# Three layer norms applied on VectorE instead of ScalarE, with a new order of the image loop

## The chip, the cores and the metric

The kernel runs on one core of a Trainium2 chip. The core has engines that run side by side, each through its own list of instructions: TensorE (PE in the profile: matrix products, with its weight loads as PEld), VectorE (DVE), ScalarE (ACT), GpSimd (POOL), and SyncE (SP), which here only issues DMA transfers. They share SBUF (on-chip memory of 128 partitions) and wait for each other by semaphores; TensorE writes into PSUM, a second, small memory of 8 banks. The metric is the device time of one execution in microseconds.

## The reference, cut to what matters

Eight images of 256 channels and 16 x 16 positions pass through two blocks. The first block (windowed attention in two branches, a convolution, a batch norm) ends in an MLP on tokens; the second block is causal attention with rotary positions and then a mixture of 8 experts, of which 2 count for a token. Three layer norms over the 256 channels of a token lie in that part:

```
out = feat + relu(batchnorm(y))                 # y: the first block's convolution
t = tokens(out)                                 # [8, 256 tokens, 256 channels]
t = t + fc2(gelu(fc1(layernorm(t) * n3_w + n3_b)))          # norm 1: MLP
t = t + attention(layernorm(t)) @ w_out                     # norm 2: QKV, 16 heads of 16
for e in range(8):                                          # norm 3: MOE
    out += combine[:, e] * (layernorm(t) @ expert_w[e].T)
# layernorm(v) = (v - mean(v)) / sqrt(var(v) + 1e-5)
```

A product in float32 is made of three in float16: the operands are split into a high part (a rounded copy) and a low part (the rest).

## The kernel before, in words

Three stages run one after another: `prepare` (weights), `windows` (the first block up to its convolution, 378 us of the profiled span) and `images` (418 us), in which all of the change lies. In `images` a token matrix of one image is two tiles of 128 tokens by 256 channels.

A list, the same for all engines, sets the order in `images`: `image_order()` (line 168) lays the steps of `MLP_SLOT` (line 152) and `IMAGE_SLOT` (line 156) on a time axis and sorts them. A step ("expert", 1, 3) in turn c means: step `expert`, for image c - 1, part 3. Every engine walks through the list and runs its own function of that name, if it has one; so each engine's queue has that order, and an instruction that waits holds up all behind it on its engine.

- The MLP loop takes one image per turn: `load` (ACT relu, DVE adds it to the loaded input), `tokens` (PE transposes, ACT copies to `t1`, DVE statistics, POOL deviation), `mlp_normalise`, `mlp_channels` (PE transposes the normalised tile, ACT applies weight and bias and makes the high part), `mlp_low` (DVE low part), `widen` (PE 24 matmuls, ACT gelu and high part, POOL low part `hl`), `narrow` (PE 24 matmuls, DVE adds into `z`), `statistics` of norm 2. `mlp_base` (POOL) adds a bias to `t1`; IN_MLP = 4 buffers hold `t1`.
- The image loop, in what is called a slot here, works on five images at once. In slot c: image c attends in four groups of heads (`attend` PE and ACT exp; `split` ACT high part `e2h`, POOL low part `e2l`; `weigh` PE and DVE), image c + 1 finds the maxima of its scores (`maxima` 0 to 11: PE writes one PSUM bank, DVE reduces it, and the next one needs the bank back), image c + 2 makes its queries and keys (`rotate`, `stack` with a trip through DRAM on SP's queue, `values`), image c + 3 takes norm 2 (`qkv_normalise`, `qkv_channels`, `qkv_low`), and image c - 1 ends: `out_project` (PE; DVE makes `t3`), `moe_statistics` (DVE, POOL), norm 3, `norm_channels` (PE transposes, ACT high part), `logits` (DVE low part, PE, a chain of small DVE operations for the gate), `expert` 0 to 7 (PE 12 matmuls each, DVE accumulates), `store` (SP).
- The first images are filled in beside the MLP loop, from turn FILL_FROM on, each over FILL_SLOT turns. All later slots come after it (FILL_END only has to be large enough).

A norm has three parts. DVE takes mean and variance of each token (`statistics`, lines 1255 to 1266). POOL makes 1/sqrt(var + eps) as `rstd`, and with two more small operations `centre` = -mean * rstd (`deviation`, lines 1198 to 1213). ACT applies `x * rstd + centre` to the two tiles, one instruction each (line 1094), and PE transposes the result (line 913).

## Time and profile before

| | us |
|---|---|
| median of 3 runs (range) | 797.91 (797.61 to 798.17) |
| the profiled execution's own time | 798.17 |
| its span, first to last instruction | 796.4 |
| `prepare` and `windows` | 378 |
| `images`: fill, up to the first `attend` | 111.0 |
| `images`: slot 0 | 35.0 |
| `images`: slots 1 to 4, each | 35.8 to 36.1 |
| `images`: slots 5, 6, 7, 8 | 37.3, 37.2, 29.5, 24.6 |

A slot is counted from the start of its `out_project` on PE to that of the next. PE is the busiest engine. The mean granted clock of TensorE is 0.906 of full speed: stretches of it are at 0.50, that is 1.2 instead of 2.4 GHz. Each row of the windows view gives, after the stretch and its length, the busy time of PE, PEld, DVE, ACT and POOL with the instructions counted, the granted clock, the DMA share and GB/s.

### The profile page before, as it was taken

What the parts mean: (1) busy time and instruction counts of PE and PEld (TensorE: products, weight loads), DVE (VectorE), ACT (ScalarE), POOL (GpSimd) and SP (SyncE); (2) the same over time, 40 slices, a digit from 0 to 9 for tenths busy, and PEclk for the clock granted to TensorE, in tenths of its full rate; (3) what the DMA queues carried; (4) which work ended last, traced back from release to release, by engine and by line L of the source; (5) the groups of instructions that cost most, each with busy time, mean ns of one, the idle gap of its engine ahead of it and who ended that gap; (6) DMA issues with size and microseconds to landing.
All of it is one profiled execution on the core that took longest, in us unless ns stands there. A gap on an engine that the chain in (4) does not pass through costs nothing.

```text
span 796.4 us, 20147 instructions
## 1 busy us (share of the span) xinstructions
PE 639.5 (80%) x8800; PEld 538.0 (68%) x8800; DVE 498.0 (63%) x1102; ACT 328.0 (41%) x510; POOL 208.4 (26%) x193
## 2 busy tenths in 40 slices
PE   5355797979797979687479576899999899989776
PEld 5345576868686868665368465678787787868665
DVE  2267678687878787821445353558677776847455
ACT  3134343443435343400697514453536355342420
POOL 0100000000000000000468542635446373633330
PEclk8575899999999999898599798889999999989898
DMA  5120301010101000000112403213140413220000
...
DMA packets 28263, 29.76 MB, mean 37 GB/s; under 512 B 1936, under 2 KB 22544, under 8 KB 28048
## 3 DMA queue, kind: packets, MB, share of 16 engines
...
q14 instruction: 18, 0.15, 0.1%
...
## 4 chain that ended last, share of the span: by engine, by line
PE 31%; DVE 7%; ACT 5%; POOL 3%; DMA 3%; issue 2%; SPq 1%; DVEq 0%; POOLq 0%; ACTq 0%
PE ps L214 17%; PE ps L1050 3%; PE ps L1002 3%; DMA ks<-rope_scratch 2%; PE ps L1028 2%; DVE mx L1318 2%; PE ps L1031 2%; POOL hl L1224 1%; PE ps L1034 1%; PE ps L1005 1%; PE ps L913 1%; ACT wide L1138 1%; DVE acc L1408 1%; SPq L897 1%; DVE st L1260 1%
## 5 line engine op out<-in xcount | busy, mean ns | idle before, releaser
L1238 POOL TENSOR_TENSOR e2l<-prob,e2h 128x1536 f16<-128x1536 f32 x32 | 98.7, 3103 | 18.5 <-ACT e2h L1173 18.5
L214 PE MATMUL ps<-secondh,ch_moe 128*128 128x256 f16 (+1 forms) x320 | 82.6, 266 | 3.3 <-DVE cl_moe L1271 3.0
L214 PE MATMUL ps<-yh,wconvh 128*128 128x256 f16 x288 | 80.7, 280 | 3.3 <-DVE yl L755 3.3
L214 PE MATMUL ps<-secondh,cl_moe 128*128 128x256 f16 (+1 forms) x320 | 82.7, 265 | 0.0
L1318 DVE TENSOR_REDUCE mx<-ps 128x2 f32<-128x512 f32 (+1 forms) x96 | 65.4, 682 | 27.1 <-PE ps L1005 27.1
L214 PE MATMUL ps<-secondl,ch_moe 128*128 128x256 f16 (+1 forms) x320 | 82.4, 264 | 0.0
L214 PE MATMUL ps<-yh,wconvl 128*128 128x256 f16 x288 | 80.9, 281 | 0.0
L214 PE MATMUL ps<-yl,wconvh 128*128 128x256 f16 x288 | 80.5, 280 | 0.0
L635 POOL TENSOR_TENSOR rstd<-mv,eps 128x4 f32<-128x4 f32 x8 | 1.6, 201 | 265.7 <-DVE mv L660 265.7
L1167 ACT ACTIVATE prob<-ps 128x1536 f32<-128x1536 f32 x32 | 46.5, 1452 | 54.3 <-PE ps L1034 54.3
L1408 DVE SCALAR_TENSOR_TENSOR acc<-ps,gate,acc 128x256 f32<-128x256 f32 x112 | 49.0, 479 | 21.7 <-PE ps L214 21.7
L1002 PE MATMUL ps<-ks,qs 80*128 80x128 f16 (+1 forms) x256 | 38.5, 254 | 22.8 <-DVE mx L1318 17.7
L1173 ACT ACTIVATE e2h<-prob 128x1536 f16<-128x1536 f32 x32 | 47.2, 1477 | 5.1 <-PE ps L1050 4.1
L1002 PEld LDWEIGHTS ps<-ks,qs 80*128 80x128 f16 x256 | 18.7, 99 | 36.2 <-DVE mx L1318 27.6
L587 ACT ACTIVATE prob<-prob 128x1024 f32<-128x1024 f32 x16 | 16.9, 1058 | 61.8 <-DVE prob L708 61.2
L1028 PE MATMUL ps<-qs,ks 80*128 80x256 f16 (+1 forms) x256 | 40.0, 261 | 2.3 <-DVE shift L1339 1.4
L494 PE MATMUL ps<-cst,prob 128*128 128x128 f32 x128 | 21.2, 328 | 24.0 <-ACT prob L587 24.0
L1031 PE MATMUL ps<-shift,headb 128*128 128x256 bf16 (+1 forms) x256 | 40.1, 261 | 0.0
L609 ACT ACTIVATE z<-ps,vec 128x256 f32<-128x256 f32 x16 | 7.6, 475 | 76.7 <-PE ps L214 76.7
L1202 POOL TENSOR_TENSOR rstd<-mv,eps 128x2 f32<-128x2 f32 x24 | 4.7, 197 | 128.8 <-DVE mv L1265 128.8
L214 PEld LDWEIGHTS ps<-secondh,ch_moe 128*128 128x128 f16 x320 | 31.2, 99 | 8.9 <-DVE cl_moe L1271 3.8
L494 PEld LDWEIGHTS ps<-cst,prob 128*128 128x128 f32 x128 | 18.2, 172 | 28.2 <-issue 27.2
...
## 6 DMA issues: line engine op xcount, KB each, us to landing
...
```

Source lines behind the costliest of these rows:

```text
L214: last = nc.tensor.matmul(out_ap, lhs[x], rhs[w], start=done == 0, stop=done == n - 1)
L494: last = nc.tensor.transpose(psum[p][:, c0:c0 + P], prob[:, c0:c0 + P], ident)
L587: nc.scalar.activation(e, e, ACT.Exp).then_inc(exp_done[p], 1)
L1002: nc.tensor.matmul(to[:, m * keys:(m + 1) * keys], qs[p][:, gr * GH + h, q0:q0 + P], ks[p][:, gr * GH + h, 0:keys], start=m == 0, stop=False)
L1028: nc.tensor.matmul(to[:, n * width:(n + 1) * width], ks[p][:, gr * GH + h, k0:k0 + P], qs[p][:, gr * GH + h, q0:TOK], start=n == 0, stop=F ...
L1031: nc.tensor.matmul(to[:, n * width:(n + 1) * width], headb[:, gr * GH + h, :], shift[p][:, q0:TOK], start=False, stop=False)
L1050: last = nc.tensor.matmul(bank(0, 3)[:, c0:c0 + w], e[n % 2][:, e0:e0 + P], v[c % 3][:, kt, gr * GH + h, 0:w], start=(kt, m) == (0, 0), st ...
L1167: nc.scalar.activation(prob[n % 2][:], bank(0, 0, 3), ACT.Exp, scale=SOFTMAX_SCALE).then_inc(exp2, 1)
L1173: nc.scalar.activation(eh[n % 2][:], prob[n % 2][:], ACT.Copy).then_inc(e2_hi, 1)
L1238: nc.gpsimd.tensor_tensor(el[n % 2][:], prob[n % 2][:], eh[n % 2][:], ALU.subtract).then_inc(e2_lo, 1)
L1318: nc.vector.tensor_reduce(mx[c % 2][:, q0 // P, h0:h0 + len(heads)], bank(1, 1).rearrange("p (h m) -> p h m", m=keys), op=ALU.max, axis=AX ...
L1408: nc.vector.scalar_tensor_tensor(acc[c % 2][:, t, :], back_bank(e)[:, t * C:(t + 1) * C], gate[:, t, e:e + 1], (t3 if e == 0 else acc[c % ...
```

## The change

The three `normalise` steps move from ACT to DVE, as one `scalar_tensor_tensor` per tile, (x - mean) * rstd, with `rstd` spread over the 256 channels as second tensor. The POOL operations that made `centre`, their buffers and semaphores go; POOL's step keeps two operations. `moe_normalise` becomes part of the DVE step `norm_channels`. `MLP_SLOT`, `IMAGE_SLOT` and the three constants get new values. No other step's body changes.

```diff
--- before.py
+++ after.py
@@ -150,19 +150,19 @@
 MLP, QKV, MOE = range(3)
 IN_MLP = 4
 MLP_SLOT = [
-    ("load", 0), ("widen", 4), ("mlp_normalise", 2), ("mlp_base", 2), ("mlp_low", 3), ("narrow", 5),
+    ("widen", 4), ("mlp_low", 3), ("narrow", 5), ("mlp_normalise", 2), ("load", 0), ("mlp_base", 4),
     ("statistics", 5), ("tokens", 1), ("mlp_channels", 2)]
-FILL_FROM, FILL_SLOT, FILL_END = 4.25, 3.0, 30.75
+FILL_FROM, FILL_SLOT, FILL_END = 4.0, 3.0, 25.25
 IMAGE_SLOT = [
-    ("out_project", 1), ("store", 2), ("moe_statistics", 1), ("split", 0, 0), ("maxima", -1, 0), ("attend", 0,
-    1), ("maxima", -1, 1), ("maxima", -1, 2), ("moe_normalise", 1), ("rotate", -2, 0), ("split", 0, 1),
-    ("maxima", -1, 3), ("norm_channels", 1), ("attend", 0, 2), ("logits", 1), ("rotate", -2, 1), ("expert", 1,
-    0), ("attend", 0, 3), ("stack", -2), ("maxima", -1, 4), ("weigh", 0, 0), ("expert", 1, 1), ("rotated_low",
-    -2), ("maxima", -1, 5), ("split", 0, 2), ("expert", 1, 2), ("weigh", 0, 1), ("maxima", -1, 6), ("expert", 1,
-    3), ("maxima", -1, 7), ("split", 0, 3), ("expert", 1, 4), ("maxima", -1, 8), ("values", -2), ("maxima", -1,
-    9), ("weigh", 0, 2), ("expert", 1, 5), ("maxima", -1, 10), ("expert", 1, 6), ("maxima", -1, 11),
-    ("qkv_normalise", -3), ("expert", 1, 7), ("weigh", 0, 3), ("out_channels", 0), ("shifts", -1),
-    ("shift_rows", -1), ("out_split", 0), ("qkv_channels", -3), ("attend", -1, 0), ("qkv_low", -3)]
+    ("out_project", 1), ("moe_statistics", 1), ("split", 0, 0), ("qkv_low", -2), ("attend", 0, 1), ("maxima",
+    -1, 0), ("norm_channels", 1), ("maxima", -1, 1), ("attend", 0, 2), ("logits", 1), ("expert", 1, 0),
+    ("split", 0, 1), ("weigh", 0, 0), ("maxima", -1, 2), ("rotate", -2, 0), ("split", 0, 2), ("attend", 0, 3),
+    ("maxima", -1, 3), ("expert", 1, 1), ("maxima", -1, 4), ("rotate", -2, 1), ("expert", 1, 2), ("maxima", -1,
+    5), ("stack", -2), ("rotated_low", -2), ("expert", 1, 3), ("maxima", -1, 6), ("expert", 1, 4), ("maxima",
+    -1, 7), ("weigh", 0, 1), ("maxima", -1, 8), ("expert", 1, 5), ("qkv_normalise", -3), ("maxima", -1, 9),
+    ("weigh", 0, 2), ("maxima", -1, 10), ("store", 2), ("expert", 1, 6), ("split", 0, 3), ("expert", 1, 7),
+    ("maxima", -1, 11), ("weigh", 0, 3), ("out_channels", 0), ("shifts", -1), ("shift_rows", -1), ("values",
+    -2), ("out_split", 0), ("attend", -1, 0), ("qkv_channels", -3)]
 
 
 def image_order():
@@ -811,8 +811,6 @@
         st = [one(f"st2{m}", [P, 2, 6]) for m in range(3)]
         mv = [one(f"mv2{m}", [P, B, 2, 2]) for m in range(3)]
         rstd = [one(f"rstd2{m}", [P, B, 2]) for m in range(3)]
-        centre = [one(f"centre{m}", [P, B, 2]) for m in range(3)]
-        minus = one("minus", [P, 2])
         ch = {MLP: pair("ch_mlp", [P, HALVES, TOK], f16), QKV: [one("ch_qkv", [P, HALVES, TOK], f16)] * 2,
               MOE: [one("ch_moe", [P, HALVES, TOK], f16)] * 2}
         cl = {MLP: pair("cl_mlp", [P, HALVES, TOK], f16), QKV: [one("cl_qkv", [P, HALVES, TOK], f16)] * 2,
@@ -839,8 +837,7 @@
         bn = one("bn", [P, HALVES, 6])
 
         xc_loaded, spilled, stacked, stored = (sems(n) for n in ("xc_loaded", "spilled", "stacked", "stored"))
-        ln = {n: [sem(f"ln_{n}{m}_") for m in range(3)] for n in ("stats", "mv", "eps", "rstd", "minus", "centre", "norm",
-                                                               "tr")}
+        ln = {n: [sem(f"ln_{n}{m}_") for m in range(3)] for n in ("stats", "mv", "eps", "rstd", "norm", "tr")}
         (relu_done, t0_done, t0_tr, t1_done, fc2_base, affine2, mlp_hi, mlp_lo, fc1_done, gelu_done, hid_hi, hid_lo,
          fc2_done, t2_done, n2_hi, n2_lo, qk2_done, v2_done, v2_hi, v2_lo, rope_a, rope_b, rot_done,
          rot_hi, rot_lo, scores2, max2, mx_step, shift_tr, shift_done, weights2, exp2, e2_hi, e2_lo, pv2, recip2, o2_done, o2_tr, o2_hi, o2_lo,
@@ -1088,25 +1085,6 @@
             def high_part(m, src, done):
                 nc.scalar.activation(flat(ch[m][0]), src, ACT.Copy).then_inc(done, 1)
 
-            def normalise(c, m, src):
-                act.wait_ge(ln["centre"][m], c + 1)
-                for t in range(TILES):
-                    last = nc.scalar.activation(tn[m][c % 2][:, t, :], src[:, t, :], ACT.Identity,
-                                                scale=rstd[m][:, c, t:t + 1], bias=centre[m][:, c, t:t + 1])
-                last.then_inc(ln["norm"][m], 1)
-
-            def mlp_normalise(c):
-                freed(act, ln["tr"][MLP], c - 1)
-                normalise(c, MLP, t1[c % IN_MLP])
-
-            def qkv_normalise(c):
-                freed(act, ln["tr"][QKV], c)
-                normalise(c, QKV, tokens_of(c))
-
-            def moe_normalise(c):
-                freed(act, ln["tr"][MOE], c)
-                normalise(c, MOE, t3)
-
             def load(c):
 
                 freed(act, t0_done, c - 1)
@@ -1188,7 +1166,6 @@
 
             act.wait_ge(bn_step, 8)
             run({"load": load, "tokens": tokens, "mlp_channels": mlp_channels, "widen": widen,
-                 "mlp_normalise": mlp_normalise, "qkv_normalise": qkv_normalise, "moe_normalise": moe_normalise,
                  "qkv_channels": qkv_channels, "stack": stack, "values": values, "attend": attend,
                  "split": split, "out_channels": out_channels, "norm_channels": norm_channels,
                  "logits": gate_logits})
@@ -1204,12 +1181,6 @@
                     pool.wait_ge(ln["eps"][m], c + 1)
                     nc.gpsimd.tensor_tensor(rstd[m][:, c, :], rstd[m][:, c, :], half[:, 0:2], ALU.pow)\
                         .then_inc(ln["rstd"][m], 1)
-                    nc.gpsimd.tensor_tensor(centre[m][:, c, :], mv[m][:, c, :, 0], minus[:], ALU.mult)\
-                        .then_inc(ln["minus"][m], 1)
-                    pool.wait_ge(ln["rstd"][m], c + 1)
-                    pool.wait_ge(ln["minus"][m], c + 1)
-                    nc.gpsimd.tensor_tensor(centre[m][:, c, :], centre[m][:, c, :], rstd[m][:, c, :], ALU.mult)\
-                        .then_inc(ln["centre"][m], 1)
                 return step
 
             def mlp_base(c):
@@ -1239,12 +1210,11 @@
 
             nc.gpsimd.memset(half[:], -0.5).then_inc(half_set, 1)
             nc.gpsimd.memset(eps[:], EPS).then_inc(half_set, 1)
-            nc.gpsimd.memset(minus[:], -1.0).then_inc(half_set, 1)
             for n in range(3):
                 nc.gpsimd.memset(vh[n][:], 1.0).then_inc(ones_set, 1)
             for p in R2:
                 nc.gpsimd.memset(shift[p][:], 0.0).then_inc(shift_set, 1)
-            pool.wait_ge(half_set, 3)
+            pool.wait_ge(half_set, 2)
             pool.wait_ge(bn_step, 3)
             nc.gpsimd.tensor_tensor(bn[:, :, 2], bn[:, :, 2], half[:, 0:2], ALU.pow).then_inc(bn_step, 1)
             run({"tokens": deviation(MLP), "mlp_base": mlp_base, "widen": widen, "statistics": deviation(QKV),
@@ -1266,6 +1236,14 @@
                     last.then_inc(ln["mv"][m], 1)
                 return step
 
+            def normalise(c, m, src):
+                dve.wait_ge(ln["rstd"][m], c + 1)
+                for t in range(TILES):
+                    last = nc.vector.scalar_tensor_tensor(tn[m][c % 2][:, t, :], src[:, t, :], mv[m][:, c, t, 0:1],
+                                                          rstd[m][:, c, t:t + 1].to_broadcast([P, C]),
+                                                          ALU.subtract, ALU.mult)
+                last.then_inc(ln["norm"][m], 1)
+
             def low_part(c, m, src, high_done, done):
                 dve.wait_ge(high_done, c + 1)
                 nc.vector.tensor_tensor(flat(cl[m][0]), src, flat(ch[m][0]), ALU.subtract).then_inc(done, 1)
@@ -1274,6 +1252,10 @@
                 dve.wait_ge(xc_loaded[c % 2], (c // 2 + 1) * 16)
                 dve.wait_ge(relu_done, c * 2 + 2)
                 nc.vector.tensor_tensor(xc[c % 2][:], xc[c % 2][:], relu[c % 2][:], ALU.add).then_inc(t0_done, 1)
+
+            def mlp_normalise(c):
+                freed(dve, ln["tr"][MLP], c - 1)
+                normalise(c, MLP, t1[c % IN_MLP])
 
             def mlp_low(c):
                 freed(dve, fc1_done, (c - 1) * 2)
@@ -1287,6 +1269,10 @@
                 dve.wait_ge(fc2_done, c + 1)
                 nc.vector.scalar_tensor_tensor(tokens_of(c), bank(c % 2, 2).rearrange("p (t c) -> p t c", t=TILES),
                                                1.0 / S, t1[c % IN_MLP][:], ALU.mult, ALU.add).then_inc(t2_done, 1)
+
+            def qkv_normalise(c):
+                freed(dve, ln["tr"][QKV], c)
+                normalise(c, QKV, tokens_of(c))
 
             def qkv_low(c):
                 low_part(c, QKV, bank(1, 0), n2_hi, n2_lo)
@@ -1362,6 +1348,9 @@
                 dve.wait_ge(out_done, c + 1)
                 nc.vector.scalar_tensor_tensor(t3[:], back_bank(1).rearrange("p (t c) -> p t c", t=TILES),
                                                1.0 / (S * S), tokens_of(c), ALU.mult, ALU.add).then_inc(t3_done, 1)
+
+            def norm_channels(c):
+                normalise(c, MOE, t3)
 
             def gate_logits(c):
 
@@ -1421,12 +1410,13 @@
             nc.vector.tensor_tensor(bn[:, :, 5], bn[:, :, 0], bn[:, :, 3], ALU.mult).then_inc(bn_step, 1)
             dve.wait_ge(bn_step, 6)
             nc.vector.tensor_tensor(bn[:, :, 4], col("bnb", 0, 2), bn[:, :, 5], ALU.subtract).then_inc(bn_step, 2)
-            run({"load": load, "tokens": statistics(MLP, lambda c: t1[c % IN_MLP], t1_done),
+            run({"load": load, "tokens": statistics(MLP, lambda c: t1[c % IN_MLP], t1_done), "mlp_normalise": mlp_normalise,
                  "mlp_low": mlp_low, "narrow": narrow, "statistics": statistics(QKV, tokens_of, t2_done),
-                 "qkv_low": qkv_low,
+                 "qkv_normalise": qkv_normalise, "qkv_low": qkv_low,
                  "rotate": rotate, "values": values, "maxima": maxima, "shifts": shifts, "shift_rows": shift_rows,
                  "weigh": weigh, "out_split": out_split, "out_project": out_project,
-                 "moe_statistics": statistics(MOE, lambda c: t3, t3_done), "logits": gate_logits, "expert": expert})
+                 "moe_statistics": statistics(MOE, lambda c: t3, t3_done), "norm_channels": norm_channels,
+                 "logits": gate_logits, "expert": expert})
 
 
 def constants():
```

Worked out, the order around norm 3 in slot c becomes: `out_project`, `moe_statistics`, `split` 0, `qkv_low`, `attend` 1, `maxima` 0, `norm_channels`, `maxima` 1, `attend` 2, `logits`. Before it was: `out_project`, `moe_statistics`, `split` 0, `maxima` 0, `attend` 1, `maxima` 1, `maxima` 2, `moe_normalise`, `rotate` 0, `split` 1, `maxima` 3, `norm_channels`, `attend` 2, `logits`. Norm 2 of image c + 3 lies between `expert` 5 and `maxima` 9.

## Rows read from the trace of the kernel before

**Rows 1.** The page of the profile: PE's share, and the granted clock in 40 slices.

```profile
PE 639.5 (80%) x8800; PEld 538.0 (68%) x8800; DVE 498.0 (63%) x1102; ACT 328.0 (41%) x510; POOL 208.4 (26%) x193
...
PEclk8575899999999999898599798889999999989898
```

**Rows 2.** Windows: fill, slot 0, slots 2, 5, 6, 7, 8; columns as above.

```profile
378.00:489.00 111.00, 76.94 (x578) 61.78 (x578) 51.72 (x127) 62.03 (x118) 60.29 (x88) 0.83 0.25 50
489.00:524.03 35.03, 28.70 (x330) 22.07 (x331) 16.11 (x34) 17.22 (x16) 16.87 (x7) 0.81 0.27 43
...
559.95:595.76 35.81, 33.77 (x436) 28.68 (x435) 26.66 (x67) 17.14 (x18) 18.01 (x10) 1.00 0.28 46
...
667.73:705.05 37.32, 34.83 (x431) 29.22 (x430) 26.00 (x66) 15.56 (x15) 18.00 (x10) 0.96 0.27 46
705.05:742.27 37.22, 32.85 (x395) 26.68 (x394) 22.93 (x59) 13.79 (x13) 13.57 (x8) 0.91 0.03 9
742.27:771.79 29.52, 24.44 (x331) 20.98 (x330) 14.79 (x43) 13.91 (x13) 13.54 (x8) 0.93 0.03 10
771.79:796.40 24.61, 15.00 (x124) 12.14 (x124) 11.77 (x34) 1.90 (x4) 1.25 (x4) 0.86 0.03 11
```

**Rows 3.** Timeline of PE, slot 3: start, length, instruction, idle before and its releaser.

```profile
593.98 0.39 PE L1028 MATMUL ps<-qs,ks 80*128 80x256 f16 x2
...
601.09 0.39 PE L1002 MATMUL ps<-ks,qs 80*128 80x256 f16 x2 [0.79 <-DVE mx L1318]
...
601.43 0.27 PE L214 MATMUL ps<-ch_qkv,secondh 128*128 128x256 f16 x1
601.54 0.27 PE L214 MATMUL ps<-ch_qkv,secondl 128*128 128x256 f16 x1
```

**Rows 4.** Timeline of DVE, slots 2 and 3.

```profile
577.26 0.87 DVE L1408 SCALAR_TENSOR_TENSOR acc<-ps,gate,acc 128x256 f32<-128x256 f32 x2 [0.72 <-PE ps L214]
...
597.34 0.69 DVE L1363 SCALAR_TENSOR_TENSOR t<-ps,z 128x512 f32<-128x512 f32 x1 [2.08 <-PE ps L214]
598.07 0.75 DVE L1260 BATCH_NORM_STATS2 st<-t 128x6 f32<-128x256 f32 x2
```

**Rows 5.** Timelines of POOL and ACT, start of slot 3.

```profile
599.52 0.71 POOL L1205 TENSOR_TENSOR rstd<-rstd,half 128x2 f32<-128x2 f32 x1
600.20 0.20 POOL L1207 TENSOR_TENSOR centre<-mv,minus 128x2 f32<-128x2 f32 x1
...
600.69 6.16 POOL L1238 TENSOR_TENSOR e2l<-prob,e2h 128x1536 f16<-128x1536 f32 x2
...
597.56 1.48 ACT L1173 ACTIVATE e2h<-prob 128x1536 f16<-128x1536 f32 x1
600.90 1.08 ACT L1094 ACTIVATE tn_moe<-t,centre,rstd 128x256 f32<-128x256 f32 x2
```

**Rows 6.** Timelines of DVE and POOL in the fill; then line 1384: ns min/median/max.

```profile
431.92 2.17 DVE L1281 TENSOR_TENSOR cl_mlp<-wide,ch_mlp 128x512 f16<-128x512 f32 x1
...
431.41 2.13 POOL L1224 TENSOR_TENSOR hl<-wide,hh 128x1024 f16<-128x1024 f32 x1 [0.41 <-ACT hh L1141]
433.50 2.80 POOL L1228 TENSOR_TENSOR rot<-rot,turned 128x1024 f32<-128x1024 f32 x1
...
L1281 DVE TENSOR_TENSOR cl_mlp<-wide,ch_mlp x8: 679/684/2171, 393.5 to 448.6; 128x512 f16<-128x512 f32 x8
...
L1384 DVE TENSOR_TENSOR cmp<-lg x8: 280/541/679, 534.8 to 781.4; 128x128 f32<-128x128 f32 x8
```

**Rows 7.** Timeline of PE: two turns of the MLP loop, the first maxima, the end.

```profile
402.81 0.63 PE L913 MATMUL ps<-cst,tn_mlp 128*128 128x128 f32 x4 [3.16 <-ACT tn_mlp L1094]
...
410.26 0.63 PE L913 MATMUL ps<-cst,tn_mlp 128*128 128x128 f32 x4 [1.14 <-ACT tn_mlp L1094]
...
456.01 0.48 PE L1002 MATMUL ps<-ks,qs 80*128 80x128 f16 x4 [3.69 <-DMA ks<-rope_scratch]
...
777.99 1.12 PE L913 MATMUL ps<-cst,tn_moe 128*128 128x128 f32 x4 [4.73 <-ACT tn_moe L1094]
```

## The prediction

> **What bounds the kernel now.** I read the page first: PE is busy 80% of the span, DVE 63%, ACT 41%, POOL 26%, and the granted clock dips in the middle and towards the end [rows 1]. Then the windows, cut where a slot begins: in slot 2 PE is busy 33.8 of 35.8 us at full clock, DVE 26.7, ACT 17.1, POOL 18.0 [rows 2]. So ACT, which the change relieves, is less than half full there, and DVE, which it loads, is 74% full. In the fill all three helpers have 52 to 62 us of work in 111 us. Then PE's timeline in a slot. A product of 256 columns is issued every 0.11 us, so a step of 12 (`expert`, `rotate`, `values`, `out_project`) takes 1.31; an `attend` takes 1.78 (593.98 to the `out_project` at 595.76); a `maxima` takes 0.34, but two directly behind each other are 1.29 apart, as the second waits for DVE's reduction of the first [rows 2, 3]. PE in its order is the bound, and what it waits for is a DVE step.
>
> **Direct prices.** Two tiles on DVE: a pair of 128x256 instructions takes 0.75 (statistics, one SBUF input) to 0.87 (accumulate, PSUM and SBUF) [rows 4]. I take 0.8 a norm; the form with two SBUF inputs at this size isn't in the trace, and the same row pairs bound it while nothing else disturbs it. In place of it go 1.08 on ACT and some 0.5 on POOL (from `centre` at 600.20 to the next instruction at 600.69) [rows 5]. DVE in a slot goes from 26.7 to 28.3 of 35.8, still under PE. ACT's and POOL's gain is worth nothing in a slot, for neither bounds it; it is worth something where PE stands and waits for the norm: once at the end.
>
> **Norm 3 in a slot, where it now stands.** Count from the start of `out_project` on PE, 595.76. DVE's `t3` starts at +1.58, statistics follow, POOL's power ends at 599.52 + 0.71, +4.47 [rows 4, 5]. Before, PE had four `maxima`, an `attend` and a `rotate` in between. Now it has `out_project` 1.31, `attend` 1.78, `maxima` 0.34 and is at `norm_channels` at +3.43. DVE would be done at 4.5 + 0.8 = +5.3, so PE stands 1.9. Gone are the two waits for a reduction ahead of `rotate`: 0.95 for the one at 601.09 (1.29 less 0.34) and about 0.5 for its forerunner, by the same reckoning [rows 3].
>
> **Norm 2 in a slot.** It sits on DVE between `expert` 5 and `maxima` 9. `maxima` 10 on PE has only `weigh` 2 ahead of it, so the reduction of 9, delayed by 0.8, holds it up. I take 1.3: the 0.8, and 0.5 because DVE's accumulate of `expert` 5 comes just before. Order alone then makes a slot 1.9 + 1.3 - 1.45 = 1.8 us longer. Bounds: 0 (the stalls only replace others) and 3.
>
> **POOL in the way, the largest term.** A DVE instruction that reads two tensors from SBUF doesn't run beside a POOL tensor operation here. `cl_mlp` takes 0.68 in the median, but 2.17 when it is issued at 431.92 into POOL's `hl` (431.41 to 433.54): it ends 0.55 after that, and POOL's next instruction takes 2.80. The small `cmp` of the gate takes 0.28 at best and 0.54 in the median, as in most slots it starts under an `e2l` [rows 6]. Operations of DVE with a PSUM input run beside `e2l` at their usual length (`acc` at 577.26 to 579, `t3`). The new instruction reads `t3`, `z` or `t1` and the spread `rstd`, all from SBUF. And right behind the power that makes `rstd`, POOL has the `e2l` of `split` 0, whose high part is ready at 599.04, +3.28; one takes 3.08 (two in 6.16) [rows 5]. POOL needs no semaphore of another engine there, so it starts first: 4.47 to 7.55. DVE's norm runs 7.6 to 8.4, and PE stands from 3.43 to 8.45: 3.1 more than without. If DVE got the first tile in, the second would still wait for the same end. Norm 2 is hit as well: from the end of `weigh` 1, ACT's `e2h` takes 1.5 and POOL's `e2l` of `split` 3 lasts until +4.6, while DVE reaches the norm at about +3.2 (`maxima` 8 with a wait of 0.5, `expert` 5, accumulate): 1.4 more.
>
> The Trainium skill, "SBUF — State Buffer", section "SBUF: two separate sides", states the rule for this: DVE and GpSimd share one pair of ports, an exclusive lock held for a whole instruction, taken by DVE operations with two SBUF inputs against a GpSimd operation that reads SBUF. By that rule, the 2.17 us of `cl_mlp` is a wait for the lock, and each new norm is open to it. Without it the two terms of 3.1 and 1.4 would be nothing.
>
> **Clock.** A PE that stands long falls to 1.2 GHz: behind the idle 4.73 at the end its four transposes take 1.12 against 0.63 [rows 7]. From the granted clock of a window follows the time at the lower level, 2 x (1 - clock) x length: 3.0 us in slot 5, 6.7 in slot 6, 4.1 in slot 7, 6.9 in slot 8, none in slot 2 [rows 2]. Slots 1 to 4 will get stalls of 5 us. Bounds: 0, and the 6.9 of slot 8, of which half is lost, 3.4. I take 2.4 us at the lower level, 1.2 lost, since part of it falls into time in which PE waits anyway.
>
> **Slots.** Slots 1 to 4: 1.8 + 3.1 + 1.4 + 1.2 = 7.5 each, 30 us. Slot 5 has no norm 2 and slot 6 neither it nor `rotate`; both already have a slow clock: +4 and +3. In slot 7 there are no `maxima`; its norm comes 0.8 sooner by the shorter chain and 3 later by `e2l`: +2. Slot 8 has no `e2l`: PE waits for rstd + 0.8 instead of rstd + 0.5 + 1.08, so -0.8. Together +38.
>
> **Fill and slot 0.** Gains: the first norm needs neither `centre` nor ACT's 1.08 and comes about 1.2 sooner, and `narrow` 0 no longer stands behind the next image's norm, base and channels (about 2 more); `narrow` 5 now stands ahead of the first `maxima`, which idled 3.69 for the DMA of `ks` [rows 7]. That is -7. `mlp_base`, two turns later, has its four buffers of `t1` for cover. Losses: a turn of the MLP loop takes 7.45 (402.81 to 410.26) [rows 7], ACT-bound. In the new order its chain is `narrow` on DVE 0.7 + norm 0.8 + latencies 0.25, then transposes 0.45 and 2 x 2.62 on PE, 7.4: no gain. But at the time of the norm POOL is in `hl` (2.13) [rows 6] and `mlp_base`, so one tile waits behind each: up to 1.8 a turn over four or five turns, less where `rotate` fills PE. I take +6; bounds 0 and +10. Slot 0 I leave as it is. Sum of both: -1.
>
> **Sum.** 798.17 (the profiled execution; the median of the runs is 0.26 less) + 38 - 1 = 835.
>
> **Rivals.**
> - *The lock doesn't take this form* (the spread input, one number per partition, may not count as a second tensor). For: `rstd` is 128x1, and no row has this form at this size. Against: nothing in rows 6 needs more than two SBUF inputs. Then slots 1 to 4 cost 1.8 + 0.6 of clock, 10 in all, slots 5 to 8 about -1, the fill -7: 800.
> - *Faster.* The new order hides norm 3 altogether: the stall at `norm_channels` only takes the place of idle time that the slot has anyway, in front of `maxima` and `out_channels`. It decides if that stall stays under the 1.45 that go, that is if the norm is done by +4.9. Then only the fill and the end count: 798 - 7 - 1 = 790. Against: POOL's power alone ends at +4.47, and two tiles don't fit into 0.4.
> - *Lock and clock.* As forecast, but each 5 us stall costs what slot 8 shows, 3.4 instead of 1.2, in slots 1 to 6: +13, 848. For: the length of the stall is that of slot 8. Against: the stall comes amid dense work.
>
> **Chances.** Forecast 0.55, lock and clock 0.15, no lock 0.14, faster 0.12, a mixture at 810 to 820 0.04. Of no lock I count half as within 0.2% (1.6 us, about what a measurement of this kernel can tell from no change) and half as slower. The range of 801 to 850 leaves out the faster case and part of no lock. Faster 0.12, same 0.07, slower 0.81.
>
> **What would show it.** DVE's norm of norm 3: two instructions that together last about 4 us instead of 0.8, ending where POOL's first `e2l` of the slot ends; PE idle about 5 us before the transposes of `tn_moe`; a slot of about 43 us; granted clock under 1.0 in slots 1 to 4; a wait of PE for `mx` of about 2.5 us behind norm 2; first `attend` at 489 within 4 us. If the norm's instructions last 0.4 us each beside `e2l`, the lock is wrong and with it the size. If the slot stays at 36 us, the walk of the order is wrong too.

## The result and the profile after

The changed kernel takes 856.16 us in the median of 4 runs (848.88 to 857.48), the one before 798.01 (797.61 to 798.17). The ratio is 1.071, with a 95% interval of 1.066 to 1.076. So it is slower, as forecast, but by 58 us instead of 37: 835 was 21 too low, and 856 lies 6 us above the upper end of the range. The profiled execution took 856.0, with a span of 854.2.

The page of the kernel after, the lines that answer to [rows 1]:

```profile
PE 657.0 (77%) x8800; PEld 552.1 (65%) x8800; DVE 552.3 (65%) x1150; ACT 303.1 (35%) x462; POOL 200.9 (24%) x144
...
PEclk8667899999999899987887796998889899999997
```

PE's busy time rose by 17.5 us without one more matmul: the same matmuls at a lower clock. The rest of the 58 is time in which PE stands. The windows, cut at the same events as [rows 2] (`images` starts at 376.4 in both kernels; then the first `attend`, then each `out_project`):

```profile
376.40:496.00 119.60, 82.25 (x574) 64.84 (x575) 71.34 (x148) 51.64 (x94) 56.49 (x60) 0.79 0.22 48
496.00:534.30 38.30, 27.80 (x336) 21.68 (x335) 20.42 (x36) 16.26 (x15) 17.38 (x7) 0.78 0.26 39
534.28:579.37 45.09, 36.86 (x436) 31.09 (x435) 32.14 (x71) 14.92 (x15) 17.72 (x8) 0.92 0.21 32
579.37:627.08 47.71, 39.10 (x435) 32.43 (x435) 32.25 (x71) 14.84 (x15) 17.71 (x8) 0.86 0.21 34
627.08:673.25 46.17, 37.76 (x436) 31.73 (x436) 32.14 (x71) 14.85 (x15) 17.73 (x8) 0.89 0.20 35
673.25:717.28 44.03, 35.62 (x436) 30.61 (x435) 32.12 (x71) 14.84 (x15) 17.71 (x8) 0.92 0.21 34
717.28:759.09 41.81, 35.38 (x432) 30.25 (x432) 29.76 (x69) 14.84 (x15) 17.71 (x8) 0.92 0.22 39
759.09:797.25 38.16, 31.27 (x394) 25.96 (x395) 24.98 (x61) 12.51 (x11) 13.22 (x6) 0.96 0.10 20
797.25:828.60 31.35, 24.23 (x330) 20.73 (x329) 18.07 (x45) 12.81 (x11) 13.21 (x6) 0.95 0.03 10
828.60:854.20 25.60, 16.82 (x124) 12.97 (x124) 12.66 (x36) 0.81 (x2) 0.89 (x2) 0.71 0.03 11
```

Set against the forecast, in us:

| part | before | after | difference | forecast |
|---|---|---|---|---|
| fill and slot 0 | 147.6 | 157.9 | +10.3 | -1 |
| slots 1 to 4 | 143.7 | 183.0 | +39.3 | +30 |
| slots 5 to 8 | 128.7 | 136.9 | +8.2 | +8 |

The three differences make the 57.8 between the spans. In slot 4, the timelines of POOL and DVE for norm 3, then for norm 2, and PE behind each:

```profile
677.02 0.71 POOL L1182 TENSOR_TENSOR rstd<-rstd,half 128x2 f32<-128x2 f32 x1
677.70 3.09 POOL L1209 TENSOR_TENSOR e2l<-prob,e2h 128x1536 f16<-128x1536 f32 x1
...
677.15 0.68 DVE L1304 TENSOR_REDUCE mx<-ps 128x4 f32<-128x512 f32 x1
677.76 3.70 DVE L1242 SCALAR_TENSOR_TENSOR tn_moe<-t,mv,rstd 128x256 f32<-128x256 f32 x2
...
681.52 1.11 PE L910 MATMUL ps<-cst,tn_moe 128*128 128x128 f32 x4 [4.59 <-DVE tn_moe L1242]
...
703.29 3.10 POOL L1209 TENSOR_TENSOR e2l<-prob,e2h 128x1536 f16<-128x1536 f32 x1 [0.47 <-ACT e2h L1151]
...
704.61 2.46 DVE L1242 SCALAR_TENSOR_TENSOR tn_qkv<-z,mv,rstd 128x256 f32<-128x256 f32 x2
...
707.73 0.39 PE L999 MATMUL ps<-ks,qs 80*128 80x256 f16 x2 [2.61 <-DVE mx L1304]
```

The power that gives `rstd` ends at 677.7. POOL's `e2l` and DVE's norm start 0.06 apart, and the norm's two tiles end at 681.46, 0.67 behind the end of `e2l`: the first tile has waited, the second has its 0.4 to itself. At norm 2 `e2l` ends at 706.39, and the norm at 707.07. The four transposes at 681.52 take 1.11 instead of 0.63: PE's clock has fallen meanwhile. The waits of PE in the whole kernel after (total us, times, longest):

```profile
PE ps L910 <- DVE tn_moe L1242: 35.0, 8, 4.9
PE ps L999 <- DVE mx L1304: 30.5, 28, 2.8
...
PE ps L910 <- DVE tn_mlp L1242: 17.6, 7, 4.0
```

### The profile page after: what moved, and what is told of

The parts are those of the page before. It is cut to its first block, busy times and chain, and to the rows that moved or that the text cites. A ratio compares the mean times of both kernels' runs of the same rounds, so it can differ in the third digit from the quotient of the medians.

```text
span 854.2 us, 20069 instructions
## 1 busy us (share of the span) xinstructions
PE 657.0 (77%) x8800; PEld 552.1 (65%) x8800; DVE 552.3 (65%) x1150; ACT 303.1 (35%) x462; POOL 200.9 (24%) x144
## 3 DMA queue, kind: packets, MB, share of 16 engines
q1 hardware_dynamic: 28176, 28.49, 14.5%
q8 instruction: 69, 1.13, 0.5%
## 4 chain that ended last, share of the span: by engine, by line
PE 33%; DVE 15%; ACT 2%; issue 2%; POOL 2%; DMA 1%; SPq 0%; DVEq 0%; POOLq 0%; ACTq 0%
PE ps L214 19%; DVE tn_moe L1242 3%; PE ps L910 3%; DVE mx L1304 3%; PE ps L999 2%; PE ps L1025 2%; PE ps L1028 2%; DVE tn_qkv L1242 2%; DVE acc L1397 1%; DVE tn_mlp L1242 1%; PE ps L1031 1%; PE ps L1047 1%; PE ps L1002 1%; DMA ks<-rope_scratch 1%; DVE st L1230 1%
## 5 line engine op out<-in xcount | busy, mean ns | idle before, releaser
L214 PE MATMUL ps<-secondh,ch_moe 128*128 128x256 f16 (+1 forms) x320 | 85.1, 275 | 3.4 <-DVE cl_moe L1249 3.4
L214 PE MATMUL ps<-secondh,cl_moe 128*128 128x256 f16 (+1 forms) x320 | 85.8, 275 | 0.0
L214 PE MATMUL ps<-secondl,ch_moe 128*128 128x256 f16 (+1 forms) x320 | 85.7, 274 | 0.0
L1397 DVE SCALAR_TENSOR_TENSOR acc<-ps,gate,acc 128x256 f32<-128x256 f32 x112 | 49.0, 479 | 30.9 <-PE ps L214 30.1
L999 PE MATMUL ps<-ks,qs 80*128 80x128 f16 (+1 forms) x256 | 41.4, 267 | 31.7 <-DVE mx L1304 30.5
L1086 ACT ACTIVATE ch_moe<-ps 128x512 f16<-128x512 f32 x16 | 9.6, 597 | 120.3 <-PE ps L910 120.3
L1151 ACT ACTIVATE e2h<-prob 128x1536 f16<-128x1536 f32 x32 | 46.5, 1478 | 13.9 <-PE ps L1047 13.6
L494 PE MATMUL ps<-cst,prob 128*128 128x128 f32 x128 | 24.2, 361 | 25.9 <-ACT prob L587 25.9
L494 PEld LDWEIGHTS ps<-cst,prob 128*128 128x128 f32 x128 | 20.6, 188 | 29.9 <-issue 29.0
```

The source lines that it names most:

```text
L214: last = nc.tensor.matmul(out_ap, lhs[x], rhs[w], start=done == 0, stop=done == n - 1)
L494: last = nc.tensor.transpose(psum[p][:, c0:c0 + P], prob[:, c0:c0 + P], ident)
L999: nc.tensor.matmul(to[:, m * keys:(m + 1) * keys], qs[p][:, gr * GH + h, q0:q0 + P], ks[p][:, gr * GH + h, 0:keys], start=m == 0, stop=False)
L1151: nc.scalar.activation(eh[n % 2][:], prob[n % 2][:], ACT.Copy).then_inc(e2_hi, 1)
L1397: nc.vector.scalar_tensor_tensor(acc[c % 2][:, t, :], back_bank(e)[:, t * C:(t + 1) * C], gate[:, t, e:e + 1], (t3 if e == 0 else acc[c % ...
```

## The experiments

Lengths of slots are windows from one `out_project` to the next; "low" is the part of a stretch at 1.2 GHz, by the granted clock as in the prediction. Ratios are to the kernel before.

**Which half costs: the order or the engine.** e1_order_only takes the new lists and leaves the three norms on ACT; e2_move_only takes the old lists and moves the norms.

```diff
 e1:  kernel before, with MLP_SLOT, FILL_* and IMAGE_SLOT of the kernel after
             def norm_channels(c):
+                moe_normalise(c)
 e2:  kernel after, with MLP_SLOT, FILL_* and IMAGE_SLOT of the kernel before
```

> The new order with the norms left on ACT. Theory (DVE's norm waits for POOL, and what follows from it makes nearly all of the 58 us): without DVE's norm, norm 3 ends at rstd + 0.5 (centre) + 1.1, so PE stands some 2.7 us at norm_channels instead of 4.6; 12 to 20 us over the slots, fill a few us better than before: 803 to 815. Rival (the order is the cause, whoever applies the norm): 835 or more, with the first attend at 495 as in the changed kernel.

> The old order with the norms on DVE. Theory: DVE's norm 3 comes just as POOL starts two e2l in a row, and its first tile waits 3 us; norm 2 waits about 1 us; slots 3 to 4 us longer, fill 5 us longer: 820 to 835. Rival (the order is the cause): under 803.

Measured: the order alone 809.21 us, ratio 1.015 [1.011, 1.020]; the move alone 837.34, 1.048 [1.041, 1.055]. Added they give 1.063, the whole change 1.071. The move alone is just above its forecast. Both kernels with the norms on DVE (e2 and the kernel after) are also without the two `centre` operations on POOL, which turns out to count further down. A window of slot 3 of the order alone:

```profile
602.36:639.97 37.61, 33.79 (x436) 29.25 (x436) 26.22 (x67) 16.93 (x19) 18.08 (x10) 1.00 0.26 45
```

37.6 (slot 1 takes 40.0) against 35.8 is the +1.8 that the prediction gave to the order. That the size is hit is luck: the forecast was for norms on DVE, and here PE waits 1.66 for the DMA of `ks` and 0.71 for norm 3 on ACT. Slots 1 to 4 of e2 take 41.3 to 42.1.

**Which operands make DVE wait.** Four kernels after, each with one edit: a tensor_scalar in place of the two-tensor form (e3); the same in widths of 129 and 127 (e12); norm 3 alone with one operand in PSUM (e15; the PSUM bank holds old numbers, so this kernel has the time of a norm but not its result); `e2l` in four instructions (e6).

```diff
 e3:
-  nc.vector.scalar_tensor_tensor(tn[m][c % 2][:, t, :], src[:, t, :], mv[m][:, c, t, 0:1],
-                                 rstd[m][:, c, t:t + 1].to_broadcast([P, C]), ALU.subtract, ALU.mult)
+  nc.vector.tensor_scalar(tn[m][c % 2][:, t, :], src[:, t, :], mv[m][:, c, t, 0:1],
+                          rstd[m][:, c, t:t + 1], ALU.subtract, ALU.mult)
 e12, around the line of e3, with w0:w1 in place of the last ":" of tn and src:
+  for w0, w1 in ((0, 129), (129, C)):
 e15, in norm_channels:
+  nc.vector.scalar_tensor_tensor(tn[MOE][0][:, t, :], back_bank(0)[:, t * C:(t + 1) * C],
+                                 mv[MOE][:, c, t, 0:1], t3[:, t, :], ALU.subtract, ALU.mult)
 e6:
-  nc.gpsimd.tensor_tensor(el[n % 2][:], prob[n % 2][:], eh[n % 2][:], ALU.subtract)
+  for q in range(4):
+      part = slice(q * GW // 4, (q + 1) * GW // 4)
+      nc.gpsimd.tensor_tensor(el[n % 2][:, part], prob[n % 2][:, part], eh[n % 2][:, part], ALU.subtract)
```

> The changed kernel, with tensor_scalar (mean and rstd as per-partition scalars, one tensor read from SBUF) in place of scalar_tensor_tensor with a spread rstd. Theory (it is the second SBUF tensor that has to wait for POOL): each norm instruction lasts 0.4 to 0.5 us beside POOL, PE stands 2 us at norm_channels, 803 to 820. Rival (any DVE instruction from SBUF to SBUF of this size waits): norm instructions of 2 to 3 us remain, 850 or more.

> The changed kernel with the norm as tensor_scalar, each tile cut into 129 and 127 columns. The tensor_scalar of 256 columns waited for POOL although it reads one tensor. 
> The changed kernel, where norm 3 reads one operand from PSUM and one from SBUF: (stale PSUM bank - mean) * t3, so norm 3 has wrong numbers, and what follows works on them in the same time. Theory (an instruction waits for POOL if it needs DVE's second SBUF read or its double rate; with one operand in PSUM it needs neither): the two instructions last 0.9 us in all beside e2l, PE's wait falls from 4.6 to 1.5 to 2 us: 822 to 838. Rival (DVE waits for POOL with every instruction this long): 850 or more.

> The changed kernel with each e2l of POOL cut into four instructions of a quarter each (some 0.8 us). Theory (a DVE instruction waits until the POOL instruction ahead of it ends, and gets its turn between two): each of the two norm tiles waits for at most one quarter, so norm 3 takes some 2.4 us instead of 3.7 and no norm instruction lasts over 1.6 us; 840 to 852. Rival (DVE has to wait until POOL is idle): instructions of 3 us remain, 855 or more.

Measured: e3 849.18, ratio 1.065 [1.062, 1.068]; e12 848.84, 1.068 [1.062, 1.073]; e15 823.31, 1.036 [1.033, 1.040]; e6 842.16, 1.057 [1.052, 1.062]. DVE's norm 3 by duration (ns min/median/max) in e3, e12, e15 and e6, in this order:

```profile
L1242 DVE TENSOR_SCALAR tn_moe<-t,mv,rstd x16: 400/410/3174, 531.0 to 828.4; 128x256 f32<-128x256 f32 x16
```

```profile
L1243 DVE TENSOR_SCALAR tn_moe<-t,mv,rstd x32: 331/334/3109, 529.1 to 822.5; 128x129 f32<-128x129 f32 x16, 128x127 f32<-128x127 f32 x16
```

```profile
L1355 DVE SCALAR_TENSOR_TENSOR tn_moe<-ps,mv,t x16: 474/476/485, 532.7 to 801.6; 128x256 f32<-128x256 f32 x16
```

```profile
L1246 DVE SCALAR_TENSOR_TENSOR tn_moe<-t,mv,rstd x16: 479/1126/1130, 535.0 to 820.8; 128x256 f32<-128x256 f32 x16
```

With a single SBUF tensor the wait stays (3174 ns), so my reading that it takes two SBUF inputs was too narrow. The tensor_scalar runs faster from SBUF than from PSUM, as the operations of line 668 by duration show in the kernel before:

```profile
L668 DVE TENSOR_SCALAR xn<-xw,mv,rstd x16: 404/408/414, 28.5 to 298.7; 128x256 f32<-128x256 f32 x16
L668 DVE TENSOR_SCALAR xn<-ps,mv,rstd x16: 531/536/540, 29.2 to 299.5; 128x256 f32<-128x256 f32 x16
```

`xw` is in SBUF, `ps` in PSUM. This form waits beside `e2l` as well, and widths of 129 and 127 don't change it. With one operand in PSUM no tile waits, though `e2l` starts 0.06 ahead of it (657.92 against 657.98) as in the kernel after: the longest is 485 ns. And with `e2l` in pieces the longest tile is 1.13 us: DVE waits for the end of the instruction that POOL is in, not for POOL's queue. Not every DVE instruction on SBUF waits, though. In the kernel after, the statistics of `z`, which read one SBUF tensor and write 6 numbers a partition, keep their usual length under a POOL operation (timelines of POOL and DVE):

```profile
408.48 1.73 POOL L1189 TENSOR_TENSOR t<-t,fc2b 128x512 f32<-128x512 f32 x1
409.00 0.74 DVE L1230 BATCH_NORM_STATS2 st<-z 128x6 f32<-128x256 f32 x2
```

The Trainium skill, "SBUF — State Buffer", section "SBUF: two separate sides", has the lock taken by a DVE operation with two SBUF inputs or in a mode that uses both ports, and by whichever engine starts first, for the whole instruction. The trace agrees: 3.31 us at the longest with two SBUF tensors (after), 3.17 for tensor_scalar (e3), and 0.485 with one of the two in PSUM (e15). That tensor_scalar runs in such a mode is not shown directly; its 0.41 us from SBUF against 0.54 from PSUM only fits it. The experiments with the pair, below, show what being first is worth.

**Moving POOL's work away.** e4 is the kernel after with `split` 0 behind norm 3.

```diff
-    ("out_project", 1), ("moe_statistics", 1), ("split", 0, 0), ("qkv_low", -2), ("attend", 0, 1), ("maxima",
-    -1, 0), ("norm_channels", 1), ("maxima", -1, 1), ...
+    ("out_project", 1), ("moe_statistics", 1), ("qkv_low", -2), ("attend", 0, 1), ("maxima",
+    -1, 0), ("norm_channels", 1), ("split", 0, 0), ("maxima", -1, 1), ...
```

> The changed kernel with split 0 behind norm_channels in the list, so that POOL has no e2l when norm 3 comes. Theory: norm 3's two instructions last 0.9 us in all, PE's wait there falls from 4.6 to about 2 us in 7 slots, and less of the clock is lost: 825 to 838. Rival (the wait at norm_channels has another cause): 850 or more, with waits at norm_channels of 4 us or more.

Measured: 840.51, ratio 1.054 [1.049, 1.059]. Norm 3 no longer waits (485 ns a tile at the longest) and PE's wait for it falls from 35.0 to 16.2 us in all, but slots 1 to 4 still take 42.7 to 44.8 us, with 3.4 to 10.6 at the low clock, and the total lies above the forecast of 838, and PE's waits for `mx` stay at 30.9 us in all. A list with `split` moved has stalls of its own that I didn't follow up, so the lock's share isn't read from this kernel; e15 and e18 keep the order.

**The clock.** e5 is the kernel after with 38 matmuls, whose result nobody reads, where PE waits for norm 3; e17 adds 22 ahead of `maxima` 10.

```diff
 e5, on PE ahead of the wait for norm 3:
+  for n in range(38):
+      nc.tensor.matmul(back_bank(0)[:, 0:TOK], cl[MOE][0][:, 0, 0:P], hi["wexp"][:, 0:TOK], start=n == 0, stop=n == 37)
 e17, besides, on PE ahead of maxima n == 10 (c >= 2):
+  for k in range(22):
+      nc.tensor.matmul(bank(1, 0)[:, 0:TOK], ch[MOE][0][:, 0, 0:P], hi["wexp"][:, 0:TOK], start=k == 0, stop=k == 21)
```

> The changed kernel, with 38 matmuls of 256 columns on PE ahead of its wait for norm 3 (4.1 us at 2.4 GHz; they write a PSUM bank that the transposes overwrite). They leave DVE's wait for POOL as it is and only keep PE busy. Theory A (the clock is the term of the forecast that was too small: each stall costs 2.4 GHz over 3.4 to 6.8 us behind it, some 4 us lost a slot in slots 1 to 4): the time at the lower level in slots 1 to 4 falls from 37.5 us to under 10, 836 to 846. Theory B (the waits themselves make the difference, the slow clock lies under them): 853 to 862.

> As e5_filler, with 22 more matmuls ahead of PE's wait for maxima 10, so that both long waits of a slot are filled. Theory A (the clock): no time at the lower level in slots 1 to 4, slots of 42.0 to 42.8 us against 43.4 to 44.0 with the first filler: 834 to 841. If slots stay at 43.5 or more, the rest is waits.

Measured: e5 840.61, ratio 1.054 [1.048, 1.060]; e17 840.05, 1.056 [1.054, 1.058]. Windows of slots 1 to 4 of e17:

```profile
532.76:574.83 42.07, 40.28 (x497) 34.89 (x496) 32.16 (x72) 15.00 (x15) 17.74 (x8) 1.00 0.22 35
574.83:617.18 42.35, 40.18 (x495) 34.91 (x495) 32.25 (x71) 14.83 (x15) 17.73 (x8) 1.00 0.21 35
617.18:659.22 42.04, 40.18 (x496) 34.93 (x496) 32.14 (x71) 14.85 (x15) 17.72 (x8) 1.00 0.24 41
659.22:701.27 42.05, 40.19 (x496) 34.92 (x496) 32.14 (x71) 14.84 (x15) 17.72 (x8) 1.00 0.22 40
```

DVE and POOL do the same work as after, PE is at 2.4 GHz throughout, and a slot takes 42.1. This is the slot of the prediction without its clock term: 35.8 + 1.8 + 3.1 + 1.4 = 42.1. After, the four slots are 183.0 long, here 168.5: the low clock costs 14.5 us in them, 3.6 a slot, where 1.2 was forecast. With the first filler alone these slots take 43.4 to 44.0, 174.7 together, at a granted clock of 0.96: 14 us at 1.2 GHz are left in them, more than the 10 that the expectation allowed. In the whole kernel the fillers give back 16 us of the 58, and the second adds nothing to that: the 6.2 us that it saves in slots 1 to 4 are lost in slots 5 and 6, which have no norm 2 to wait for and take 41.7 and 40.2 with it, 39.7 and 36.5 without.

**Which norm.** On the kernel before, DVE takes the MLP norm alone (e10), norm 3 alone (e11) or norm 2 alone (e14); e13 has the new MLP list alone. On the new order, e16 leaves norm 2 on ACT and gives the other two to DVE. POOL's two `centre` operations stand in all five kernels, behind each power.

```diff
 e10, e11, e14: one of the three leaves ACT, and DVE gets it in the form of the change
-  "mlp_normalise": mlp_normalise,   (e11: moe_normalise, e14: qkv_normalise)   in ACT's run({...})
+  the same                                                                     in DVE's run({...})
 e13:
-    ("load", 0), ("widen", 4), ("mlp_normalise", 2), ("mlp_base", 2), ("mlp_low", 3), ("narrow", 5),
+    ("widen", 4), ("mlp_low", 3), ("narrow", 5), ("mlp_normalise", 2), ("load", 0), ("mlp_base", 4),
 e16:  e1 with mlp_normalise and norm_channels' normalise(c, MOE, t3) in DVE's run({...}), qkv_normalise in ACT's
```

> The kernel before, with the norm of the MLP alone moved to DVE (old order, the other two norms on ACT). It touches only the fill. Theory: it makes the 7 us by which the fill was longer with the old order and all norms on DVE (its tiles wait for hl and mlp_base): 801 to 807, slots as before. Rival (the fill is longer for norm 2's sake): within 2 us of the kernel before.

> The kernel before, with norm 3 alone moved to DVE. Theory: its first tile waits 2 to 3 us for e2l, and slots 1 to 4 are 4 to 5 us longer each, slots 5 to 7 as much: 815 to 830. Rival (norm 2's wait makes most of the longer slots): 800 to 810.

> The kernel before, with norm 2 alone moved to DVE (old order). If the three moves add up, norm 2 has what is left of the 44 us of all three after 31 for norm 3 and 1 for the MLP: some 12 us, of them 6 to 8 in fill and slot 0, 806 to 812. If they don't add up (it is the three together that fill up DVE): within 3 us of the kernel before.

> The kernel before with the new MLP list alone (norms on ACT, old image list). It tells whether the fill's expected gain of 7 us is lost to the MLP list. If the list is the loser (ACT's norm comes right behind load, with narrow ahead of it): fill 3 us or more longer than before, 800 to 805. If not: 793 to 799.

> The changed kernel with norm 2 back on ACT (new order, norms 1 and 3 on DVE). Theory: the wait of 2.6 us at maxima 10 falls under 0.8 in slots 1 to 4, and with it some of the slow clock: 838 to 847. Rival (norm 2's wait takes the place of idle time): 852 or more.

Measured: e10 797.25, ratio 0.996 [0.992, 1.001]; e11 825.29, 1.037 [1.032, 1.041]; e14 797.58, 1.002 [0.999, 1.006]; e13 797.43, 0.999 [0.995, 1.003]; e16 814.00, 1.024 [1.017, 1.031]. In the old order the MLP norm and norm 2 cost nothing on DVE that these runs can tell, and norm 3 alone costs three quarters of what the move of all three does (3.65% of 4.8%). The expectation that the MLP norm alone would make the fill of e2 longer (801 to 807) failed. What makes the last quarter, the three together or the pair that e2 doesn't have, these runs don't separate. In the new order norm 2, which there stands between `expert` 5 and `maxima` 9 beside an `e2l`, costs as well; e16 comes out 24 us under the lower end of its forecast. With norm 2 on ACT the fill is 109.7 us (after: 119.6) and slot 0 34.3 (38.3). One meeting in the fill, the timelines of POOL, DVE and PE of the kernel after:

```profile
412.93 2.12 POOL L1195 TENSOR_TENSOR hl<-wide,hh 128x1024 f16<-128x1024 f32 x1 [0.70 <-ACT hh L1119]
...
411.19 0.88 DVE L1242 SCALAR_TENSOR_TENSOR tn_qkv<-z,mv,rstd 128x256 f32<-128x256 f32 x2
411.99 0.68 DVE L1263 TENSOR_TENSOR cl_mlp<-wide,ch_mlp 128x512 f16<-128x512 f32 x1
413.24 3.50 DVE L1242 SCALAR_TENSOR_TENSOR tn_mlp<-t,mv,rstd 128x256 f32<-128x256 f32 x2
...
416.88 1.09 PE L910 MATMUL ps<-cst,tn_mlp 128*128 128x128 f32 x4 [3.93 <-DVE tn_mlp L1242]
```

and PE at the same turn of e16:

```profile
412.40 0.63 PE L913 MATMUL ps<-cst,tn_mlp 128*128 128x128 f32 x4 [1.33 <-DVE tn_mlp L1272]
```

After, norm 2 goes first, the MLP norm comes 0.3 behind the start of `hl`, one tile waits for `hl` and one for `mlp_base` (its 415.01 to 416.46), and PE stands 3.93 instead of 1.33. Over the fill PE's wait for `tn_mlp` is 17.6 us after and 13.9 in e16, which is 3.7 of the 9.9 us between the two fills; the granted clock is 0.79 there against 0.84. The rest is open. In slot 0 of the kernel after, the two tiles of norm 2 last 4.31 us (from 519.13), beside POOL's `rl` and an `e2l`.

What I couldn't explain by norm 2 was that in e16 norm 3, too, escaped `e2l` in slots 2, 4, 5 and 7. In its trace DVE begins in the gap of the two `centre` operations. The change removes them, and the prediction took that as a gain of 0.5 us on an engine that doesn't bound.

**The pair of 0.5 us.** The kernel after with the two `centre` operations back on POOL, for norm 3 (e18) or for all three (e19). Nobody reads their result.

```diff
 .then_inc(ln["rstd"][m], 1)
+if m == MOE:                       (e19: without this line)
+    nc.gpsimd.tensor_tensor(centre[m][:, c, :], mv[m][:, c, :, 0], minus[:], ALU.mult).then_inc(ln["minus"][m], 1)
+    pool.wait_ge(ln["rstd"][m], c + 1)
+    pool.wait_ge(ln["minus"][m], c + 1)
+    nc.gpsimd.tensor_tensor(centre[m][:, c, :], centre[m][:, c, :], rstd[m][:, c, :], ALU.mult)\
+        .then_inc(ln["centre"][m], 1)
```

> The kernel after with the two small centre operations (0.5 us together) put back on POOL behind the power of norm 3 only; nobody reads their result. The work that was removed is back, the DVE norms stay. Theory A (what decides norm 3 is who comes first at the end of the power: without the pair POOL's e2l of 3.1 us starts at that moment, 0.06 us ahead of DVE's first tile): with the pair DVE takes both tiles in 0.88 us wherever it is free at that moment, e2l starts 0.7 us later, PE's wait for norm 3 falls from 4.6 to about 1.8 us, slots 1 to 4 take 40 to 42 us, in all 825 to 838. Where DVE is in a reduction when the power ends, the wait stays. Theory B (the pair doesn't matter; in the kernel with norm 2 on ACT norm 3 escaped since everything around it was shifted): norm 3 still takes 3.7 us and the total is 855 to 860.

> The same with the pair put back for all three norms (0.5 us of POOL each, result unused). Theory A: norm 3 as in the kernel with its pair alone. Norm 2 was not met by an e2l behind its own power but by one that runs when DVE arrives, so the pair brings nothing there, and the fill loses or gains by how the MLP norm meets mlp_base behind its power: within 5 us of the kernel with the pair for norm 3 alone, 825 to 838. Theory B: 855 to 862.

Measured: e18 831.05, ratio 1.043 [1.039, 1.047]; e19 827.28, 1.038 [1.032, 1.043]. Work added to POOL makes the kernel 25 and 29 us faster. Slot 4 of e18, the timelines of POOL, DVE and PE, and its window:

```profile
661.26 0.71 POOL L1185 TENSOR_TENSOR rstd<-rstd,half 128x2 f32<-128x2 f32 x1
...
662.28 0.26 POOL L1192 TENSOR_TENSOR centre<-centre,rstd 128x2 f32<-128x2 f32 x1
662.50 3.34 POOL L1219 TENSOR_TENSOR e2l<-prob,e2h 128x1536 f16<-128x1536 f32 x1
...
662.00 0.88 DVE L1253 SCALAR_TENSOR_TENSOR tn_moe<-t,mv,rstd 128x256 f32<-128x256 f32 x2
...
662.94 0.83 PE L913 MATMUL ps<-cst,tn_moe 128*128 128x128 f32 x4 [1.77 <-DVE tn_moe L1253]
...
657.49:698.36 40.87, 35.28 (x436) 30.27 (x436) 29.31 (x71) 14.86 (x15) 18.39 (x10) 0.96 0.23 39
```

DVE starts 0.03 behind the end of the power, both tiles take 0.88, `e2l` now takes 3.34 instead of 3.09, and PE waits 1.77 (forecast for the order without the lock: 1.9) instead of 4.59. It happens in all slots that have an `e2l` but slot 6, where DVE reaches the norm at 742.46, after `e2l` has begun at 741.78. In slots 1 to 5, in which norm 3 waits neither in e19 nor in e15, the two kernels agree within 0.1 us (42.0, 42.4, 40.9, 40.9, 38.5): two ways to the same end. In slot 6 `e2l` is first in e19 too; norm 3 takes 3.38 us and the slot 39.4, against 35.7 in e15.

**Can the end be kept warm?** On the kernel before, matmuls without a reader where PE waits for norm 3 in slots 7 and 8 (e8), and besides norm 3 of the last image on DVE, where no `e2l` runs (e9).

```diff
 e8, on PE ahead of the wait for norm 3:
+  for n in range({6: 22, 7: 38}.get(c, 0)):
+      nc.tensor.matmul(back_bank(0)[:, 0:TOK], cl[MOE][0][:, 0, 0:P], hi["wexp"][:, 0:TOK], ...)
 e9, besides (34 in place of 38), for c == B - 1 on DVE instead of ACT:
+  nc.vector.tensor_scalar(tn[MOE][0][:, t, :], t3[:, t, :], mv[MOE][:, c, t, 0:1], rstd[MOE][:, c, t:t + 1],
+                          ALU.subtract, ALU.mult)
```

> The kernel before, with 22 and 38 matmuls on PE ahead of its wait for norm 3 of images 6 and 7, where it stood 2.8 and 4.7 us and the clock fell behind it. If the clock counts as theory A has it: half of the 10 us at the lower level in slots 7 and 8 comes back, less what lies under waits: 793 to 796 against 798. If it doesn't: 797 to 799.

> As before with the matmuls (34 for image 7), and norm 3 of the last image alone on DVE as tensor_scalar, where POOL has no e2l left. It comes at rstd + 0.8 instead of rstd + 0.5 + 1.1: 0.8 us under the kernel with the matmuls alone: 792 to 795. If the DVE norm cost anything there of itself, it would be no better.

Measured: e8 795.12, ratio 0.998 [0.995, 1.001]; e9 795.25, 0.998 [0.994, 1.002]. Both intervals hold 1. In the one profile of e9 slot 8 (from 768.65) takes 24.4 us, against 24.6 before. No run here shows a kernel that is clearly faster than the one before.

## Why the prediction was right in sign and wrong in size

- **What bounds, and the sign.** PE in its order, waiting for a DVE step: right. PE's two long new waits are both for DVE.
- **The lock on norm 3.** Forecast: the norm ends at +8.4 from `out_project`, PE stands 5.0. Measured: +8.2 (681.46 less 673.25) and 4.59. Right, from one row of `cl_mlp` [rows 6]. Too narrow was the condition, two SBUF inputs: e3 waits too.
- **Norm 2.** Forecast 1.3 for the order and 1.4 for the lock, 2.7; PE waits 2.61 at `maxima` 10.
- **Order.** +1.8 a slot forecast, 37.6 against 35.8 in e1, but with other stalls behind it: luck. What does bear the forecast out is PE's wait without the lock, 1.9 forecast and 1.77 in e18, and the slot of 42.1 in e17.
- **Clock: first step that failed.** The step took 2.4 us at 1.2 GHz a slot, "1.2 lost, since part of it falls into time in which PE waits anyway". In slots 1 to 4 the granted clock gives 7.2, 13.4, 10.2 and 7.0 us; e17 puts the loss at 3.6 a slot, against the bound of 3.4 that I had read from slot 8 and set aside. Four times the 2.4 that were missing are 9.6 us, and the four slots were missed by 9.3. The rival "lock and clock", 848, was the better forecast. Its "against", that the stall comes amid dense work, didn't hold: there are two stalls a slot, 4.6 and 2.6 us, and with the first filled (e5) 3.5 us of low clock a slot are left behind the second (in slot 3 its wait of 2.61 ends at 655.70, and of the whole slot only the stretch from 655 to 661 has a granted clock under 1.00).
- **Fill and slot 0: second step that failed.** -1 forecast, +10.3 measured. "That is -7" never came: the new order alone makes the fill 2.6 us longer (115.2 against 112.6 in e1, one profile each), and with the new MLP list alone the total stays within half a per cent of before (e13). And the losses were counted over the MLP norm alone. Norm 2 is in the fill too, ahead of the MLP norm on DVE; with it on ACT the fill is 2.9 us shorter than before (109.7, e16), with it on DVE 7.0 longer, and "Slot 0 I leave as it is" became +3.3, which e16 also gives back (34.3).
- **Slots 5 to 8.** +8 forecast, +8.2 measured, but by errors that cancel: +4.5, +0.9, +1.8 and +1.0 against +4, +3, +2 and -0.8. In slot 8 PE's wait for the norm did fall from 4.73 [rows 7] to 3.97, and the clock took it back: the granted 0.71 is 14.8 us at 1.2 GHz, against 6.9.
- **The pair, a cause that the sum held and didn't name.** The prediction wrote that POOL "starts first", and priced the removal of `centre` at nothing. Both stood in the same paragraphs: before, the pair held POOL from 600.20 to 600.69, ahead of `e2l` [rows 5]. Of the 58 us, 27 (by the ratios) to 29 (by the medians) hang on that removal, as e19 shows. 25 of them come back with the pair of norm 3 alone (e18), where the trace shows that it decides who comes first; the intervals of e18 and e19 overlap.

Put in a row, the ratios tell where the 7.1% is from: new order 1.015 (e1); the MLP norm and norm 3 on DVE, pair kept, 1.024 (e16); norm 2 as well, 1.038 (e19); pair removed, 1.071. The steps are worth 12, 7, 11 and 27 us of 798, but each holds its own share of low clock. The steps of 7 and 11 are little larger than the interval of e16 (5 us to either side); that of 27 is clear of all intervals. In the old order the pair doesn't save norm 3 (e11, 825): it stands behind `maxima` in DVE's list. The timelines of POOL and DVE in slot 2 of e11:

```profile
564.56 0.71 POOL L1205 TENSOR_TENSOR rstd<-rstd,half 128x2 f32<-128x2 f32 x1
...
565.73 6.33 POOL L1238 TENSOR_TENSOR e2l<-prob,e2h 128x1536 f16<-128x1536 f32 x2
...
566.67 0.69 DVE L1330 TENSOR_REDUCE mx<-ps 128x2 f32<-128x512 f32 x1 [0.60 <-PE ps L1005]
...
567.28 5.06 DVE L1272 SCALAR_TENSOR_TENSOR tn_moe<-t,mv,rstd 128x256 f32<-128x256 f32 x2
```

The power ends at 565.27, DVE is free for the norm at 567.28, and by then the first of the two `e2l` is under way. Open is why one slot of the kernel after takes 44.0 us and another 47.7 with the same work: the longer ones have more low clock, and what makes it 7.0 or 13.4 us no run tells.
